# dt of the selective scan: the sum of its two terms moves from VectorE to TensorE

### What is the reference?

```python
xp = jnp.einsum('bld,rd->blr', x, x_proj_w)
dt_in, B, C = xp[..., :64], xp[..., 64:80], xp[..., 80:]
dt = jax.nn.softplus(jnp.einsum('blr,dr->bld', dt_in, dt_proj_w) + dt_proj_b)
dA = jnp.exp(dt[..., None] * A)
dBx = dt[..., None] * B[:, :, None, :] * x[..., None]
# per token t:  h = dA_t * h + dBx_t ;  y_t = sum over the 16 states of h * C_t
y = y + D * x
```

### What does the change do?

VectorE's operation for dt goes. ScalarE makes max(z, 0) as a tile of its own (Relu), ahead of the absolute value, and TensorE writes dt over z as the sum of two products with the identity matrix, `begin_dt` and `end_dt`, in the midst of a step. `make_u` moves from ahead of scan 6 to ahead of scan 7, `add_x` from after sum 3 to after sum 5, `turn_u` from after sum 7 to after sum 8.

```diff
             def softplus_abs(i, j):
                 act.wait_ge(s["z"], at(i, j) + 1)
                 act.wait_ge(s["dt"], ONE + at(i, j))
+                A.activation(relu[:, :], z[:, :], ACT.Relu).then_inc(s["soft"], 1)
                 A.activation(ln1p[:, :], z[:, :], ACT.Abs).then_inc(s["soft"], 1)
...
-            def make_dt(i, j):
-                dve.wait_ge(s["soft"], at(i, j) * 3 + 3)
-                V.scalar_tensor_tensor(dt[:, :], z[:, :], 0.0, ln1p[:, :], ALU.max, ALU.add).then_inc(s["dt"], 1)
...
                 for n in range(S):
-                    if n == 5 and left >= 1:
-                        make_dt(i, j + 1)
-                    if n == 6 and left >= 1:
+                    if n == 7 and left >= 1:
                         make_u(i, j + 1)
                     scan(i, j, n)
...
+            def begin_dt(i, j):
+                pe.wait_ge(s["soft"], at(i, j) * 4 + 2)
+                PE.matmul(dt[:, :], ident[:, :], relu[:, :], start=True, stop=False)
+
+            def end_dt(i, j):
+                pe.wait_ge(s["soft"], at(i, j) * 4 + 4)
+                PE.matmul(dt[:, :], ident[:, :], ln1p[:, :], start=False, stop=True).then_inc(s["dt"], 1)
...
+                    if n == 2 and left >= 1:
+                        begin_dt(i, j + 1)
+                    if n == 4 and left >= 1:
+                        end_dt(i, j + 1)
                     add(i, j, n)
-                    if n == 3:
+                    if n == 5:
                         add_x(i, j)
-                    if n == 7 and left >= 1:
+                    if n == 8 and left >= 1:
                         turn_u(i, j + 1)
```

More of the change, by code:

```diff
@@ L1395, in scan_program @@
         ln1p = m.sb("ln1p", [P, T])
+        relu = m.sb("relu", [P, T])
         neg_dt = m.sb("neg_dt", [P, 2, T])
@@ L1509, in softplus_abs @@
                 act.wait_ge(s["dt"], ONE + at(i, j))
+                A.activation(relu[:, :], z[:, :], ACT.Relu).then_inc(s["soft"], 1)
                 A.activation(ln1p[:, :], z[:, :], ACT.Abs).then_inc(s["soft"], 1)
             def softplus_exp(i, j):
-                act.wait_ge(s["soft"], at(i, j) * 3 + 1)
+                act.wait_ge(s["soft"], at(i, j) * 4 + 2)
                 A.activation(ln1p[:, :], ln1p[:, :], ACT.Exp, scale=-1.0).then_inc(s["soft"], 1)
             def softplus_log(i, j):
-                act.wait_ge(s["soft"], at(i, j) * 3 + 2)
+                act.wait_ge(s["soft"], at(i, j) * 4 + 3)
                 A.activation(ln1p[:, :], ln1p[:, :], ACT.Ln, bias=1.0).then_inc(s["soft"], 1)
@@ L1651, in _ @@
             dve.sem_inc(s["scan"], RSLOTS)
-            dve.sem_inc(s["dt"], ONE)
             dve.sem_inc(s["u"], TWO)
             dve.wait_ge(s["zeroed"], 2)
-            def make_dt(i, j):
-                dve.wait_ge(s["soft"], at(i, j) * 3 + 3)
-                V.scalar_tensor_tensor(dt[:, :], z[:, :], 0.0, ln1p[:, :], ALU.max, ALU.add).then_inc(s["dt"], 1)
             def make_u(i, j):
@@ L1698, in _ @@
                 first_diags(p)
-            make_dt(0, 0)
             make_u(0, 0)
@@ L1724, in _ @@
             pe.sem_inc(s["skip"], ONE)
+            pe.sem_inc(s["dt"], ONE)
             pe.sem_inc(s["x_used"], TWO)
@@ L1803, in _ @@
             make_z(0, 0)
+            begin_dt(0, 0)
+            end_dt(0, 0)
             turn_u(0, 0)
```

### What does the profiler show before the change?

One profiled execution on the slowest core, in us unless ns is written; L12 is line 12 of the kernel. 1 busy time (PEld: TensorE's weight loads), 2 busy tenths in 40 slices (PEclk: granted clock), 3 DMA queues, 4 the chain that ended last, 5 costly groups with the idle time before them and its releaser, 6 DMA issues. The chain is left out here.

```text
span 3836.0 us, 101988 instructions
## 1 busy us (share of the span) xinstructions
PE 3525.0 (92%) x34248; PEld 2622.9 (68%) x34248; DVE 3336.6 (87%) x5291; ACT 2645.6 (69%) x5278; POOL 2670.3 (70%) x2449
## 2 busy tenths in 40 slices
PE   8878659799999999999999999999999999888786
PEld 7423159688777878777877778778777777774231
DVE  6879353499999989999999999999999999868791
ACT  5655468477767867777776777777777777656454
POOL 0012200299999989999999999999999999900121
PEclk9889879899999999999999999999999999988898
DMA  9558898622122122112212211321321111095487
GB/s 315 193 166 311 277 336 295 165 68 54 40 61 65 43 49 65 54 33 68 65 39 52 69 45 33 78 57 38 66 65 37 40 43 43 29 317 196 162 305 261
DMA packets 397763, 450.30 MB, mean 117 GB/s; under 512 B 83341, under 2 KB 215053, under 8 KB 396941
## 3 DMA queue, kind: packets, MB, share of 16 engines
q1 hardware_dynamic: 292254, 338.48, 29.4%
q10 hardware_dynamic: 105008, 105.40, 8.2%
HBM read 291.24 MB, written 152.57 MB: 116 GB/s over the span
## 5 line engine op out<-in xcount | busy, mean ns | idle before, releaser
L1716 POOL TENSOR_TENSOR scan_ch<-scan_hs,scan_c_bc 128x512 f32<-128x512 f32 x2048 | 2531.4, 1283 | 186.6 <-DMA scan_c_bc<-projected 103.5
L1677 DVE TENSOR_TENSOR_SCAN scan_hs<-scan_decay,scan_h_last,scan_bx 128x512 f32<-128x512 f32 x2048 | 2439.1, 1257 | 37.8 <-PE scan_bx L1759 34.0
L1540 ACT ACTIVATE scan_decay<-scan_neg_dt,scan_a_pos 128x512 f32<-128x512 f32 x2048 | 1405.8, 711 | 0.7 <-DVE scan_hs L1677 0.7
L1759 PE MATMUL scan_bx<-scan_b_diag,scan_u_time 64*128 64x128 f32 x16384 | 1198.6, 286 | 27.6 <-DVE scan_hs L1677 16.4
L1785 PE MATMUL scan_acc<-spare_spare,scan_ch 128*128 128x128 f32 x8192 | 1192.9, 282 | 16.4 <-POOL scan_ch L1716 11.1
L1759 PEld LDWEIGHTS scan_bx<-scan_b_diag,scan_u_time 64*128 64x128 f32 x16384 | 1002.1, 188 | 287.5 <-DVE scan_hs L1677 164.4
L1785 PEld LDWEIGHTS scan_acc<-spare_spare,scan_ch 128*128 128x128 f32 x8192 | 884.8, 141 | 266.5 <-POOL scan_ch L1716 96.6
L570 POOL TENSOR_TENSOR ffn_pre_blk<-ffn_const,ffn_ms_pre 128x128 f32<-128x128 f32 x64 | 27.5, 432 | 402.8 <-PE ffn_xp L713 285.8
L1510 ACT ACTIVATE scan_ln1p<-scan_work 128x512 f32<-128x512 f32 x128 | 76.7, 600 | 315.1 <-PE scan_work L1736 315.1
L729 PE MATMUL ffn_yp<-ffn_wb,ffn_y_slots 128*128 128x512 f32 x512 | 249.8, 634 | 7.7 <-ACT ffn_y_slots L892 7.7
L577 POOL TENSOR_TENSOR ffn_mix_blk<-ffn_const,ffn_ms 128x32 f32<-128x32 f32 x256 | 56.7, 253 | 214.3 <-PE ffn_op L764 127.2
(11 more groups left out here) (234 smaller groups left out, 3625.3 us busy)
## 6 DMA issues: line engine op xcount, KB each, us to landing
carried_rows<-x_dram SPq DMA_DIRECT2D x32, 1024.0 KB, 6.2
ffn_ring<-x_dram SPq DMA_DIRECT2D x32, 1024.0 KB, 6.4
carried_rows<-x SPq DMA_DIRECT2D x32, 1024.0 KB, 10.0
normed<-project_xT ACTq DMA_DIRECT2D x8, 4096.0 KB, 21.7
spare_spare<-normed SPq DMA_DIRECT2D x128, 256.0 KB, 2.8
scan_x_blk<-x SPq DMA_DIRECT2D x128, 256.0 KB, 2.7
x<-scan_o_sb ACTq DMA_DIRECT2D x128, 256.0 KB, 2.2
ffn_rows<-x SPq DMA_DIRECT2D x32, 1024.0 KB, 6.4
```

Source lines behind the costliest of these rows:

```text
L1540: A.activation(decay[:, n % RSLOTS, :], neg_dt[:, j % 2, :], ACT.Exp, scale=a_pos[:, j % DT, n:n + 1]).then_inc(s["decay"], 1)
L1677: V.tensor_tensor_scan(hs[:, n % HSLOTS, :], decay[:, n % RSLOTS, :], bx[n // 2 % 2][:, n % 2::2], h_last[:, j % DT, n:n + 1], ALU.mult, A ...
L1716: POOL.tensor_tensor(ch[:, n % GSLOTS, :], hs[:, n % HSLOTS, :], c_bc[:, par, n, :], ALU.mult).then_inc(s["scaled"], 1)
L1759: mm = PE.matmul(bx[p % 2][:, first:first + P], u_time[rows, j % 2, a, :], b_diag[rows, par, p, a, :, :].rearrange("p t e -> p (t e)"), st ...
```

### What were the times without the change?

| what | value |
|---|---|
| time, median of 3 | 3832.93 us (3826.76 to 3838.26) |
| the profiled execution | 3838.16 us, its span 3836.0 us |
| PE busy | 3525.0 us, 92% |
| VectorE (DVE) busy | 3336.6 us, 87% |
| GpSimd (POOL) busy | 2670.3 us, 70% |
| ScalarE (ACT) busy | 2645.6 us, 69% |
| GpSimd's product, 2048 times | 2531.4 us busy, 1283 ns each |
| VectorE's scan, 2048 times | 2439.1 us busy, 1257 ns each |

### What happened to the run time?

The kernel now needs 6.4% more time.

The changed kernel takes 4072.72 us (median of 4, 4071.36 to 4076.95) beside 3835.6 us of the kernel before (4 runs): 1.0637 times as long, 95% interval 1.0616 to 1.0658, or 237 us more. Of the two profiled executions, the stretch from the first to the last scan went from 2623.1 us (722.3 to 3345.4) to 2863.7 us (720.6 to 3584.3), 240.6 us more; so the loss is in the scan.

A forecast was written before the change was run, and what follows sets the result against it. TensorE becomes the bound at 20.8 to 21.5 us a step; with some 0.3 us of waiting, 21.1 to 21.8, taken as 1.6 us over before, times 128 = 205 us: 4040 us, 8 in 10 between 3975 and 4110.

The forecast's parts named there:

- relief of VectorE: In the scan, removing VectorE's dt operation, about 0.6 us a step, gains at most down to GpSimd's 19.7 us a step.
- The residual product, their twin: On TensorE in the scan, one existing product takes 0.96 us, so the two added identity products cost about 1.85 us a step.
- 0.4 to 1.0 us of true room: TensorE's estimated true slack per scan step, so it needs 19.0 to 19.6 us before and 20.8 to 21.5 after.
- VectorE has to wait ahead of scan 7: In each step dt reaches VectorE late and TensorE's inputs two pairs on wait for that scan, some 0.3 us a step.
- 1.6 us x 128 = 205 us, 4040 us: Over the scan's 128 steps, 21.1 to 21.8 us each adds 205 us in all, giving 4040 us.
- Any stretch of reduced clock now counts in full: With TensorE as the bound, stretches of reduced granted clock were to count in full; no size given.
- The strongest way to the other side: Modelled matmul ends overstate TensorE, whose waits absorb both products; 0.3 us a step gained, about 3795 us; faster by over 0.3%: 4%.

### Why was the prediction right, and which term it mis-sized?

The main cause of the loss is TensorE's time. Two identity products of 512 columns, 1.92 us a step, were put on an engine that had 0.67 us of room in a step of 20.08. With TensorE's load alone added to the kernel before, and VectorE's operation kept, the kernel took 3964.7 us beside 3835.96; with the changed kernel's readers of dt moved one or two places later it took 3962.75. The other part is a wait: as changed, dt comes so late in TensorE's program that VectorE stands for it and then holds TensorE up, and that is the way from 3962.75 to 4072.72 us, 110 of 237 us.

Step by step:

- *TensorE, VectorE and GpSimd are nearly full in the scan; relief of VectorE is worth no more than 0.3 us a step, down to GpSimd's.* Right (0.36 measured): without the two products the kernel took 3769.79 us with GpSimd busy in every microsecond of an undisturbed stretch, and the median step went from 20.08 to 19.72 us. The whole time fell by 66 us, or 0.52 us a step; most of the rest is in a few long steps, which cost less as well.
- *The residual product, their twin, takes 0.96 us, so the pair costs about 1.85 us a step.* Twice 0.96 is 1.92, and that is what the starts of the new products show, 0.96 us each. The granted clock was 1.00 there, that is 2.4 GHz. The Trainium skill has true FP32 as 4 passes through the array ("FP8 and Floating Point Precision", TensorE Precision Notes) and one column a cycle in each ("TensorE: Matmul & The Clock Gate", Step-by-step: what each phase is for); an estimate by these pages is 4 x 512 / 2.4 GHz = 0.85 us. The trace agrees with it for the projection of z, 0.86 us from start to start, and shows 0.1 us more for the identity products.
- *TensorE has 0.4 to 1.0 us of true room, though busy 199.4 of 200 us.* Right: its work back to back takes 21.33 us with both products (with the readers of dt later, the second product stood at 1899.32 and at 1920.65 us, with no wait for another engine between them), so 19.41 without them, 0.67 under the 20.08 of before. The busy share could not tell this. The Trainium skill ("Perfetto Trace Analysis", Identifying the Most-Contended Engine) says that the busy percentage of TensorE's matmuls is no good measure of how close a kernel is to roofline, the most that the engine could do. The trace agrees that it tells little of the room: it showed 199.4 us of 200 before, with 0.67 us of room a step, and 195.7 after the change, with more work on TensorE. The busy time of its weight loads told it no better: 159.7 us of 200 before, 157.7 with the readers later, where TensorE has no room at all.
- *VectorE has to wait ahead of scan 7, which costs some 0.3 us a step.* The mechanism was right, and this is the term that was mis-sized: 22.11 - 21.33 = 0.78 us in the step looked at, 0.81 in the median step. The prediction counted the first wait of TensorE, for scan 7 (0.30 us in the trace). But VectorE and GpSimd then run with no reserve, and TensorE catches up with them and waits twice more, 0.23 us for a later scan and 0.23 us for a product of GpSimd, which the same late scan had held up.
- *That makes 21.1 to 21.8 us a step; 1.6 us x 128 = 205 us, 4040 us.* The middle of 21.1 to 21.8 is 1.45 us over 20.0, and no reason is given for 1.6. The median step came to 22.14 us, outside that span and 2.06 over the 20.08 of before: 1.92 of products, less 0.67 of room, plus 0.81 of waits. 128 such steps are 264 us. The time was 237 us longer, well within the range, and that it was no more is partly luck, since a second thing went the other way:
- *Any stretch of reduced clock now counts in full.* Not borne out. Both kernels lose the same in the two places where the program's loop starts again and the granted clock falls: 10.7 and 7.7 us over the median step before, 10.6 and 7.7 after. And five other long steps of before, 21.0 us together, are gone. In four of them VectorE had waited for a late load from memory ahead of the product of dt and x, 13.9 us in all; after the change it waits at that place for dt alone.

The strongest way to the other side, that the modelled ends hide enough room for the pair, is refuted: the kernel before with two idle products on TensorE, for which nobody waits, took 3964.7 us, 129 more.

### What carries over to other kernels?

Before moving work to an engine, find its time back to back: take the spacing of starts where it waits for nobody, and add it up for one step. Here a busy share of 199.4 us in 200 left 0.06 us a step where the true room was 0.67, and a list of short waits gave it only as 0.4 to 1.0. Where three engines are level, an operation is worth moving only to the one that has room, and the gain ends at the next full engine. A result that is to come back out of an in-order queue should be asked for only after that queue has surely passed it: moving the readers by one or two places of sixteen gave 110 us back with no work taken away.

### What was not expected of the hardware?

An identity product of 512 columns held TensorE for 0.96 us, the projection of z, with 65 rows of weights and as many columns, for 0.86 (from its start at 1520.32 us to the next sums at 1521.18, kernel after). Whether the rows or something else in which the two differ makes the 0.1 us was not tried.

One late load costs more than its wait. In one of the long steps of the kernel before, TensorE stood still behind VectorE's wait for the load, and the granted clock fell to 0.50, that is 1.2 GHz. The first block is TensorE's next group of inputs, the second the window from 1092 to 1096 us (busy us and instructions of PE, PEld, DVE, ACT, POOL; granted clock; share of DMA, GB/s):

```profile
1091.33 2.08 PE L1759 MATMUL scan_bx<-scan_b_diag,scan_u_time 64*128 64x128 f32 x16 [2.95 <-DVE scan_hs L1677]
```

```profile
1092.00:1096.00 4.00, 4.00 (x26) 3.53 (x24) 3.96 (x4) 0.79 (x2) 4.00 (x4) 0.50 0.87 187
```

VectorE had waited 2.86 us, and the step was 5.1 us longer than the median.
